# Cross-attention and MoE block: the mean of h from value sums, h turned by halves, and split work moved past the gate

## What was changed

The values of each head get a further column, their sum over the 16 value columns (`value_sums`, VectorE), so that the weighted sum of it divided by the denominator and by 512 is the head's share of the mean. x1 is no longer x plus attention but the attention alone until x is added behind the gate. The mean of the normalized input is zero, since `xhat` still holds x minus its mean, so h minus its mean is `xhat` plus attention minus the two halves' shares `mo`. The last two groups of heads are turned into one half. Each half of `hc` is transposed on its own, the second one within the first gate product; the gate logits move behind four of the second half's matmuls. The statistics now give the variance only, from `hc`. `split_hi(3)` moves behind the statistics, `split_lo(3)`, `split_lo(4)` and the addition of x move behind `cw`, ahead of act(0). ScalarE's splits move one place later. `keep_warm` in front of the transposes has 3 matmuls, not 8.

```diff
     HD = D // H
-    HV = HD + 1
+    HE = HD + 1
+    HV = HD + 2
     MT = [(r, min(P, M - r)) for r in range(0, M, P)]
...
         def turned_sums(b):
 
-            return s_bank[0:N, 2 + b, 0:len(OUT_GROUPS[b]) * P]
+            return s_bank[0:N, (2, 3, 3)[b], (0, 0, 2 * P)[b]:(0, 0, 2 * P)[b] + len(OUT_GROUPS[b]) * P]
+
+        def half_sums(i):
+
+            return s_bank[0:N, 2 + i, 0:4 * P]
...
 # ScalarE
             copy_acc(1)
             copy_acc(2)
-            split_hi(4)
 
             for i in range(2):
...
-            split_hi(5)
+            split_hi(4)
             sc.wait_ge(negm_made, 1)
             nc.scalar.activation(pexp[:, :], lg[:, :], ACT.Exp, bias=neg_m[:, :], accum_out=pinv[:, 0:1]).then_inc(pexp_made, 1)
...
-            ahead = 6
+            ahead = 5
...
-                mine = range(ahead, min(ahead + (3 if j > 0 else 2), UNITS))
+                mine = range(ahead, min(ahead + 3, UNITS))
...
 # VectorE
-            def outputs(b):
-
-                groups = OUT_GROUPS[b]
-                heads = slice(groups[0] * GH, (groups[-1] + 1) * GH)
-                cols = slice(heads.start * HD, heads.stop * HD)
-                dve.wait_ge(o_done, b + 1)
-                acc = turned_sums(b).rearrange("p (h v) -> p h v", v=QUAD)
-                nc.vector.reciprocal(o_inv[:, heads].unsqueeze(2), acc[:, :, HD:HV]).then_inc(o_inv_made, 1)
-                dve.wait_ge(o_inv_made, b + 1)
+            def value_sums(t):
+
+                rows = MT[t][1]
+                dve.wait_ge(v_copied, V_ORDER.index(t) + 1)
+                dve.wait_ge(consts, CONSTS_V)
+                values_of = v_ext[0:rows, t, 0:H * HV].rearrange("p (h v) -> p h v", v=HV)
+                nc.vector.tensor_reduce(values_of[:, :, HE:HV], values_of[:, :, 0:HD], AX.X, ALU.add).then_inc(v_summed, 1)
+
+            def mean_share(i):
+
+                heads = slice(i * H // 2, (i + 1) * H // 2)
+                acc = half_sums(i).rearrange("p (h v) -> p h v", v=QUAD)
+                nc.vector.reciprocal(o_inv[:, heads].unsqueeze(2), acc[:, :, HD:HE]).then_inc(o_inv_made, 1)
+                dve.wait_ge(o_inv_made, i + 1)
+                nc.vector.scalar_tensor_tensor(shares[:, heads].unsqueeze(2), acc[:, :, HE:HV], 1.0 / D, o_inv[:, heads].unsqueeze(2),
+                                               ALU.mult, ALU.mult, accum_out=mo[:, i:i + 1]).then_inc(shares_made, 1)
+
+            def attended(i):
+
+                heads, cols = slice(i * H // 2, (i + 1) * H // 2), slice(i * D // 2, (i + 1) * D // 2)
+                acc = half_sums(i).rearrange("p (h v) -> p h v", v=QUAD)
+                dve.wait_ge(o_inv_made, i + 1)
                 nc.vector.tensor_tensor(x1[:, cols].rearrange("p (h d) -> p h d", d=HD), acc[:, :, 0:HD],
-                                        o_inv[:, heads].unsqueeze(2).broadcast_to([N, len(groups) * GH, HD]), ALU.mult).then_inc(o_normed, 1)
-                dve.wait_ge(o_normed, b + 1)
-                nc.vector.tensor_tensor(x1[:, cols], x1[:, cols], x_in_sb[:, cols], ALU.add).then_inc(x1_made, 1)
-                dve.wait_ge(x1_made, b + 1)
-                nc.vector.bn_stats(stats_h[:, b, :], x1[:, cols]).then_inc(bn_h, 1)
+                                        o_inv[:, heads].unsqueeze(2).broadcast_to([N, H // 2, HD]), ALU.mult).then_inc(o_normed, 1)
...
+            value_sums(1)
+            value_sums(0)
             split_lo(0)
             split_hi(1)
             split_lo(1)
+            value_sums(2)
             split_hi(2)
             split_lo(2)
-            split_hi(3)
-            split_lo(3)
-            for b in range(OUTS):
-                outputs(b)
-
-            dve.wait_ge(bn_h, OUTS)
-            carry_wait()
-            nc.vector.bn_aggr(mv_h[:, :], stats_h[:, :, :].rearrange("p b s -> p (b s)")).then_inc(bn_h, 1)
-            dve.wait_ge(bn_h, OUTS + 1)
-            for i in range(2):
-                cols = slice(i * D // 2, (i + 1) * D // 2)
-                nc.vector.tensor_scalar(xhat[:, cols], x1[:, cols], mv_h[:, 0:1], None, ALU.subtract).then_inc(hn_made, 1)
-            nc.vector.tensor_scalar(rstd_hb[:, 0:1], mv_h[:, 1:2], LN_EPS, None, ALU.add).then_inc(var_h, 1)
-            for i in range(2):
+
+            first, second = slice(0, D // 2), slice(D // 2, D)
+            dve.wait_ge(o_done, 1)
+            mean_share(0)
+            attended(0)
+            dve.wait_ge(o_normed, 1)
+            nc.vector.tensor_tensor(hc[:, first], xhat[:, first], x1[:, first], ALU.add).then_inc(z_made, 1)
+            dve.wait_ge(shares_made, 1)
+            nc.vector.tensor_scalar(xhat[:, second], xhat[:, second], mo[:, 0:1], None, ALU.subtract).then_inc(z_made, 1)
+            dve.wait_ge(o_done, OUTS)
+            mean_share(1)
+            dve.wait_ge(shares_made, 2)
+            dve.wait_ge(z_made, 2)
+            nc.vector.tensor_scalar(hc[:, first], hc[:, first], mo[:, 0:1], mo[:, 1:2], ALU.subtract, ALU.subtract).then_inc(hn_made, 1)
+            attended(1)
+            dve.wait_ge(o_normed, 2)
+            nc.vector.scalar_tensor_tensor(hc[:, second], xhat[:, second], mo[:, 1:2], x1[:, second], ALU.subtract, ALU.add).then_inc(hn_made, 1)
+
+            def hidden_lo(i):
                 dve.wait_ge(h_hi_made, i + 1)
                 ks = slice(i * KT // 2, (i + 1) * KT // 2)
                 nc.vector.tensor_tensor(h_parts[1][:, ks, :].rearrange("p k t -> p (k t)"), ht_bank[:, i, 0:KT // 2 * N],
                                         h_parts[0][:, ks, :].bitcast(F32).rearrange("p k t -> p (k t)"), ALU.subtract).then_inc(h_lo_made, 1)
-            split_lo(4)
+
+            hidden_lo(0)
+            dve.wait_ge(hn_made, 2)
+            nc.vector.bn_stats(stats_h[:, :], hc[:, :]).then_inc(bn_h, 1)
+            dve.wait_ge(bn_h, 1)
+            carry_wait()
+            nc.vector.bn_aggr(mv_h[:, :], stats_h[:, :]).then_inc(bn_h, 1)
+            dve.wait_ge(bn_h, 2)
+            nc.vector.tensor_scalar(rstd_hb[:, 0:1], mv_h[:, 1:2], LN_EPS, None, ALU.add).then_inc(var_h, 1)
+            hidden_lo(1)
+            split_hi(3)
 
             dve.wait_ge(lg_done, 1)
             dve.wait_ge(rstd_h, 1)
...
+            split_lo(3)
+            split_lo(4)
+            nc.vector.tensor_tensor(x1[:, :], x1[:, :], x_in_sb, ALU.add).then_inc(x1_made, 1)
             dve.wait_ge(cw_made, 2)
...
 # TensorE
+                pe.wait_ge(v_summed, MTS if gs[0] >= 4 or t == 2 else 2)
...
-            keep_warm(8, g_bank[:, 1, :])
-
-
-            for i in range(2):
+            keep_warm(3, g_bank[:, 1, :])
+
+            def turn_hidden(i):
                 pe.wait_ge(hn_made, i + 1)
                 for n in range(KT // 2):
                     k = i * KT // 2 + n
-                    last = nc.tensor.transpose(ht_bank[:, i, n * N:(n + 1) * N], xhat[:, k * P:(k + 1) * P], id32[0:N, 0:N])
+                    last = nc.tensor.transpose(ht_bank[:, i, n * N:(n + 1) * N], hc[:, k * P:(k + 1) * P], id32[0:N, 0:N])
                 last.then_inc(ht_done, 1)
...
                         if (j, which) == (0, 0) and a == 1:
+                            if i == 0:
+                                turn_hidden(1)
+                            else:
+                                gate_logits()
 
                             pe.wait_ge(h_lo_made, i + 1)
                         for k in ks:
                             last = nc.tensor.matmul(bank[0:N, j % 2, :], h_parts[a][:, k, :], part(u, b)[:, k, :],
                                                     start=(k == 0 and n == 0), stop=(k == KT - 1 and n == 2))
-                    if (j, which) == (0, 0) and i == 0:
-                        gate_logits()
                 last.then_inc(done, 1)
...
+            turn_hidden(0)
             pe.wait_ge(probs_made, STEPS)
             for j in range(CHUNKS):
```

More of the change, by code:

```diff
@@ L103, in xattn_moe_program @@
         x1 = sb("x1", [N, D])
-        xhat = sb("xhat", [N, D])
+        xhat, hc = sb("xhat", [N, D]), sb("hc", [N, D])
         ht = sb("ht", [P, KT, N])
         h_parts = [sb("h_hi", [P, KT, N], F32R), sb("h_lo", [P, KT, N], F32R)]
-        stats_h, mv_h, rstd_hb = sb("stats_h", [N, OUTS, 6]), sb("mv_h", [N, 2]), sb("rstd_hb", [N, 2])
+        stats_h, mv_h, rstd_hb = sb("stats_h", [N, 6]), sb("mv_h", [N, 2]), sb("rstd_hb", [N, 2])
+        shares, mo = sb("shares", [N, H]), sb("mo", [N, HALVES])
         top_l, top_s = sb("top_l", [N, 8]), sb("top_s", [N, 8])
@@ L138, in xattn_moe_program @@
         stats_x, mv_x = sb("stats_x", [N, 6]), sb("mv_x", [N, 2])
-        sq = [sb(f"sq{i}", [P, H, HV]) for i in range(2)]
-        sq_q = sb("sq_q", [N, H, HV])
+        sq = [sb(f"sq{i}", [P, H, HE]) for i in range(2)]
+        sq_q = sb("sq_q", [N, H, HE])
         ms, guess, rinv = [sb(name, [P, len(ITEMS), H]) for name in ("ms", "guess", "rinv")]
@@ L202, in xattn_moe_program @@
         k_t_made, q_t_made = sem("k_t_made"), sem("q_t_made")
+        v_summed = sem("v_summed")
```

(10 more changed lines are left out.)

## What the kernel has to compute

```python
x = x + xattn(layernorm(x), ctx, Wq, Wk, Wv)      # x: 8 x 100 x 512, ctx: 8 x 361 x 512, 32 heads of 16
h = layernorm(x)                                  # mean and variance over 512
scores = softmax(h @ gate_w.T)                    # 16 experts
cw = the 6 largest scores of each token, others 0
y = 0
for e in range(16):                               # hidden size 352 each, 5632 in all
    y += cw[:, e:e+1] * ((silu(h @ w_gate[e].T) * (h @ w_up[e].T)) @ w_down[e].T)
x = x + y
```

## Where the time went without the edit

| | |
|---|---|
| time, median of 3 | 150.06 us (149.73 to 150.63) |
| span of the profiled execution, by core | 146.9 us (core 0) to 164.5 us (core 7) |
| granted TensorE clock, core 0 / core 7 | 1.000 / 0.830 |
| PE busy, slowest core | 155.7 us (95%) |
| DVE busy, slowest core | 117.3 us (71%) |
| ACT busy, slowest core | 93.5 us (57%) |
| chain that ended last | PE 89%, DMA 5%, DVE 2% |

### Its profile

The page is one execution under the profiler, slowest core; times in us unless marked ns, Lnnn a source line. Parts: engine busy times, 40 slices in busy tenths (PEclk is TensorE's granted clock), DMA queues, the critical chain, the costliest instruction groups (busy, mean ns, idle before and its releaser), DMA issues.

```text
span 164.5 us, 2233 instructions; the slowest of 8 cores (146.9 to 164.5 us)
## 1 busy us (share of the span) xinstructions
PE 155.7 (95%) x869; PEld 110.8 (67%) x869; DVE 117.3 (71%) x138; ACT 93.5 (57%) x95; POOL 1.9 (1%) x18
## 2 busy tenths in 40 slices
PE   0979999999998999999999999999999999999993
PEld 0427568766764777777777777777777777777782
DVE  1356468999568757959879596995959779595331
ACT  3163630965885797668476665966668477620110
POOL 3000000000001000000000000000000000000000
PEclk9999888888888888888888888888888888888888
DMA  4999999993049999999999999999999100000001
GB/s 113 240 295 269 405 349 337 349 327 128 0 143 303 281 311 315 353 345 341 355 339 359 339 355 357 339 337 357 349 345 351 80 0 0 0 0 4 0 0 50
DMA packets 6387, 39.11 MB, mean 238 GB/s; under 512 B 830, under 2 KB 1030, under 8 KB 2154
## 3 DMA queue, kind: packets, MB, share of 16 engines
q1 hardware_dynamic: 6378, 38.98, 70.7%
HBM read 38.77 MB, written 0.20 MB: 237 GB/s over the span
## 4 chain that ended last, share of the span: by engine, by line
PE 89%; DMA 5%; DVE 2%; SPq 1%; issue 1%; ACT 0%
PE g_bank L904 21%; PE u_bank L904 21%; PE y_bank L925 19%; PE v_bank L762 6%; DMA ck<-in_ck 5%; PE s_bank L789 4%; PE k_bank L748 4%; PE acc_bank L808 3%; PE at_bank L915 3%; PE q_bank L731 3%; PE g_bank L954 1%; PE lg_bank L954 1%; SPq L301 1%; PE s_bank L819 1%; PE k_bank L738 1%; PE k_bank L773 1%
## 5 line engine op out<-in xcount | busy, mean ns | idle before, releaser
L530 DVE TENSOR_TENSOR w_lo<-raw,w_hi 128x2048 fp32r<-128x2048 f32 x33 | 74.6, 2282 | 0.1
L377 ACT ACTIVATE w_hi<-raw 128x2048 fp32r<-128x2048 f32 x29 | 55.4, 1915 | 12.5 <-PE y_bank L925 9.9
L691 DVE TENSOR_TENSOR a_lo<-at_bank,a_hi 128x400 fp32r<-128x400 f32 x11 | 6.3, 575 | 19.2 <-ACT a_hi L500 19.2
L500 ACT ACTIVATE a_hi<-at_bank 128x400 fp32r<-128x400 f32 x11 | 5.6, 505 | 24.8 <-PE at_bank L915 24.8
L925 PE MATMUL y_bank<-w_hi,a_hi 128*100 128x512 f32 x40 | 17.4, 435 | 0.0
L925 PE MATMUL y_bank<-w_lo,a_hi 128*100 128x512 f32 x40 | 17.3, 433 | 0.0
L925 PE MATMUL y_bank<-w_hi,a_lo 128*100 128x512 f32 x40 | 17.3, 433 | 0.0
L904 PE MATMUL u_bank<-w_hi,h_hi 128*100 128x512 f32 x44 | 16.0, 449 | 0.0
L904 PE MATMUL g_bank<-w_hi,h_hi 128*100 128x512 f32 x44 | 15.4, 436 | 0.3 <-ACT h_hi L484 0.3
L904 PE MATMUL u_bank<-w_lo,h_hi 128*100 128x512 f32 x44 | 15.3, 433 | 0.0
L904 PE MATMUL g_bank<-w_hi,h_lo 128*100 128x512 f32 x44 | 15.3, 433 | 0.0
(11 more groups left out here) (133 smaller groups left out, 189.6 us busy)
## 6 DMA issues: line engine op xcount, KB each, us to landing
raw<-in_w_moe SPq DMA_DIRECT2D x33, 1024.0 KB, 11.0
ck<-in_ck SPq DMA_DIRECT2D x4, 448.0 KB, 7.2
w_q<-in_w_qv SPq DMA_DIRECT2D x2, 512.0 KB, 11.0
w_v<-in_w_qv SPq DMA_DIRECT2D x2, 512.0 KB, 13.5
x_sb<-in_x SPq DMA_DIRECT2D x1, 200.0 KB
out<-x SPq DMA_DIRECT2D x2, 100.0 KB
gate_w<-in_gate SPq DMA_DIRECT2D x1, 32.0 KB, 13.1
```

What stands on the lines that cost most here:

```text
L377: nc.scalar.activation(part(u, 0)[:, :, :], raw[raw_index(u)][:, :, :], ACT.Copy).then_inc(hi_made, 1)
L500: nc.scalar.activation(a_parts[j % 2][0][:, :, :].rearrange("p k t -> p (k t)"), at_bank[:, j % 2, 0:FT * N], ACT.Copy).then_inc(a_hi_made, 1)
L530: nc.vector.tensor_tensor(part(u, 1)[:, :, :], raw[raw_index(u)][:, :, :], part(u, 0)[:, :, :].bitcast(F32), ALU.subtract).then_inc(lo_mad ...
L691: nc.vector.tensor_tensor(a[1][:, :, :].rearrange("p k t -> p (k t)"), at_bank[:, j % 2, 0:FT * N], a[0][:, :, :].bitcast(F32).rearrange(" ...
```

## Expected

The prediction took the kernel from the end of attention on to be bound by TensorE, whose matmuls follow one another. It summed 150.06 + 1.9 us (later transposes of act(0)) to 152.0 us, range 150.7 to 154.2 us.

## Timing with the edit

The kernel now needs 2.0% more time.

With the change the kernel takes 153.27 us (median of 4, 152.85 to 161.97); the kernel before took 149.95 us in the same comparison. The ratio is 1.0198, with a 95% interval of 1.0157 to 1.024: slower by about 3.0 us by the ratio. The run of 161.97 us, in which two cores had a granted clock of 0.89, is left out of the ratio, as is one of 165.64 us with four cores at 0.82 to 0.85 among the six runs of the first experiment, and since the page of before comes from an execution with such clocks too, rows of core 0 are compared with rows of core 0, which had the full clock in both.

The account below looks back on a forecast made before the run.

Parts of the forecast that it names:

- The first product starts earlier: Between attention and the experts: g(0) starts at 46.1 us instead of 47.68 us, 1.5 us earlier.
- The transposes inside g(0): On TensorE: the second half's transposes, now within the first gate product, may give back 0.4 us.
- The value sums: On VectorE: they fall where it has free time once split 3 has gone; no size given.
- act(0) comes late: On VectorE behind cw (52.5 us): two splits and the addition of x put act(0) at 58.7 us, its transposes 1.9 us later.
- some 3 us: TensorE's wait for act(0), once u(0) and g(1) are done at about 55.8 us.
- later chunks have no idle TensorE time to win it back: In the chunks after act(0): the delay of 1.9 us stays in full to the end.
- The clock: After TensorE's idle stretch of 3 us: its granted clock could fall for a while, pushing towards 154 us.
- The other side: Splits don't hold up act(0), the earlier g(0) counts whole: 149.0 us; chance of faster by over 0.5% 0.08.

Follow-up runs that it names:

- the first experiment: The changed kernel with split 3 (high part and rest) put back before the outputs of attention; 148.89 us, ratio 0.9962 to the kernel before.
- the head alone: The changed kernel with splits 3 and 4 back where the kernel before has them, addition of x still behind cw; 148.62 us, ratio 0.9934.

## Afterwards

### Why the prediction was right in its course and short in one term

**The cause.** The main cause of the slowdown is the order of work on VectorE: two rest splits (4.49 us together) and the addition of x (0.69 us) stand between the router weights cw and the first activation act(0), and TensorE, which has only g(1) left, waits 2.53 us for act(0). With one of the two splits put back into the attention stage, where VectorE with the change stood idle for 2.4 and 1.6 us ahead of its two reciprocals, the wait is 0.32 us and the kernel takes 148.89 us, ratio 0.9962 to before, against 1.0198 with the change. With both put back, so that the new way to the mean and the turning by halves stand alone, it takes 148.62 us (0.9934). The two intervals overlap slightly, so what the second split costs by itself, about 0.4 us, is not settled.

**The first product starts earlier: right.** It was forecast at 46.1 us and started at 46.40 us of core 0, against 47.68 us before; the earlier start of 1.28 us was forecast as 1.5 us. The way from the last turn to g(0) shrank by more than that, from 4.37 us (43.31 to 47.68) to 2.70 us (43.70 to 46.40), but the turn itself began 0.39 us later, which the forecast had not allowed for. The transposes inside g(0) were to give back up to 0.4 us: from the start of g(0) to the end of g(1) TensorE took 9.62 us (46.40 to 56.02) against 9.20 us before (47.68 to 56.88), 0.42 us. The value sums did fall into free time: VectorE still stood idle for 2.4 us ahead of the first reciprocal. What is left of the gain, 0.86 us, agrees with the 1.0 us that the head alone gained in its own run.

**act(0) comes late: right.** cw was forecast at 52.5 us and came at 52.71 us, because the logits were read at 49.99 us and not at the forecast 49.7 us: VectorE was free, and waited 0.36 us for TensorE to finish them. The activation act(0) was to be ready at 58.7 us and was at 58.49 us (57.62 + 0.87); TensorE's wait of "some 3 us" was 2.53 us. The transposes of act(0) came at 58.55 us, 1.67 us later than before, where 1.9 us had been forecast. The step "later chunks have no idle TensorE time to win it back" held: core 0's span grew from 146.9 to 148.5 us, 1.6 us.

**The clock: the term that was left out of the sum.** What fell short is the sum: the prediction reckoned 150.06 + 1.9 = 152.0 us, put the clock at nothing in it, and mentioned the clock only as something that pushes towards 154 us. Measured was a ratio of 1.0198, 3.0 us. The missing part is that on five of eight cores the idle stretch was followed by a stretch at 1.2 GHz, which made their spans 150.4 to 151.1 us instead of 148.2 to 148.6 us; the time is that of the slowest core, so it was paid in every run. With the wait filled by 8 matmuls on constant data (1.90 us), and act(0) as late as ever, all cores kept their clock (0.998 at the lowest) and the kernel took 151.20 us, a ratio of 1.0116: of the 3.0 us some 1.7 us are left without the fall of the clock, and the fall is about 1.2 us (between 0.2 and 2.3 us by the ends of the intervals). The Trainium skill, "TensorE: Matmul & The Clock Gate", section "What's actually happening", states that the array's clock is gated down when the engine has been idle and released by activity; the trace agrees on five cores, as with 0.55 and 0.60 of the clock on core 1 from 60 to 64 us, behind the wait, while three cores kept the full clock behind the same wait.

**What became of the head's gain.** It turned into wait. The order of the splits alone, put on the kernel before, made TensorE wait 1.03 us and cost a ratio of 1.0075, 1.1 us. Adding the head, which by itself gains 1.0 us, made it not faster but slower. TensorE reached the late act(0) 0.86 us earlier, which gains nothing in front of a wait. The addition of x, which came with the head, made act(0) about 0.69 us later still; with the wait filled, so that the clock did not fall, the kernel is 0.6 us slower than with the order alone (1.0116 against 1.0075, whose intervals just overlap). The rest, up to the 3.0 us of the change, is the clock.

**The other side.** The strongest way to a faster kernel was that VectorE reaches cw much sooner, or that TensorE has other work ahead of its transposes; neither was so, cw gained 0.32 us, and only g(1) stood in between.

### What to carry to other kernels

Work that is moved "out of the way" on an engine that runs in order lands in front of something else: follow that engine to its next result that another engine waits for, and compare the two times there, not at the place that was shortened. Before, that slack was 3.0 us: 1.24 us in which VectorE, done with cw, waited for u(0), and 1.73 us by which act(0) was ready early (55.15 us, wanted at 56.88 us). Into it were put 5.2 us of work (two splits and the addition of x). With one split put back it was 3.0 us of work, and the wait was only 0.32 us, although TensorE came to it earlier than before the change. A wait of TensorE can cost more than its length on a many-core kernel, because the slowest core pays the clock as well, so it is worth looking at the granted clock of every core, not only at the page of one.

### What the runs showed of the hardware

A TensorE wait of 2.53 us was enough for the clock to fall to 1.2 GHz on some cores and not on others, with waits of 2.52 to 2.56 us on all eight in the profiled execution. In the three executions with the change that enter the ratio, 5, 4 and 5 of the eight cores show a mean of 0.989. How soon it shows differs from core to core. On cores 2 and 6 already the first rows behind the wait are long, where the four transposes of act(0) take 0.56 us at the full clock (timeline of core 2):

```profile
59.03 0.93 PE L955 MATMUL at_bank<-identity,act 100*128 100x100 f32 x4 [2.52 <-DVE act L747]
59.66 1.16 PE L946 MATMUL u_bank<-w_hi,h_hi 128*100 128x512 f32 x2
```

On cores 1, 4 and 7 TensorE first goes on at the full clock. Core 7 shows it (timeline of that core; each u row is a pair, which takes 0.62 us at the full clock):

```profile
59.45 0.56 PE L955 MATMUL at_bank<-identity,act 100*128 100x100 f32 x4 [2.52 <-DVE act L747]
59.79 0.68 PE L946 MATMUL u_bank<-w_hi,h_hi 128*100 128x512 f32 x2
60.31 0.73 PE L946 MATMUL u_bank<-w_lo,h_hi 128*100 128x512 f32 x2
60.84 1.06 PE L946 MATMUL u_bank<-w_hi,h_lo 128*100 128x512 f32 x2
61.69 1.06 PE L946 MATMUL u_bank<-w_hi,h_hi 128*100 128x512 f32 x2
62.54 1.06 PE L946 MATMUL u_bank<-w_lo,h_hi 128*100 128x512 f32 x2
63.40 0.96 PE L946 MATMUL u_bank<-w_hi,h_lo 128*100 128x512 f32 x2
```

TensorE resumed at 59.45 us; the pairs grow long from 60.31 us on and from 60.84 us start 0.85 us apart, where they start 0.46 us apart in g(1) of core 0. From 64 us on core 7's clock is about full again (64.00 to 66.00 us: 0.97). Whether on cores 2 and 6 the clock fell still within the wait the rows can't show, since TensorE executed nothing there. With idle stretches of 1.03 us (the order alone on the kernel before) and of 0.78 us behind filling matmuls no core fell below 0.997 in four runs each. Why some cores were spared at 2.53 us was not settled.
